# Tail of a top-32 cross-attention and ternary FFN kernel: last four tiles in other banks and on other engines, weights transposed by DMA, loads reordered

**Trace summary.** The page is one execution under the profiler, slowest core; times in us unless marked ns, Lnnn a source line. Parts: engine busy times, 40 slices in busy tenths (PEclk is TensorE's granted clock), DMA queues, the critical chain, the costliest instruction groups (busy, mean ns, idle before and its releaser), DMA issues. The chain is left out here.

```text
span 293.2 us, 5370 instructions
## 1 busy us (share of the span) xinstructions
PE 266.3 (91%) x1520; PEld 230.1 (78%) x1528; DVE 224.3 (76%) x968; ACT 223.4 (76%) x337; POOL 177.9 (61%) x243
## 2 busy tenths in 40 slices
PE   7799999999999899999999999989999999765644
PEld 7699998999787788788879787869788877453233
DVE  2563597897988898889988999798989889765351
ACT  2457768463679978996999699959997997396781
POOL 4104881600789669856985698559856766267610
PEclk9999999999999999999999999999999999999577
DMA  6971000002000320042004200520041007000411
GB/s 225 342 267 36 3 16 21 2 1 72 3 1 2 89 55 0 10 120 56 1 18 125 38 1 18 132 35 2 18 100 27 2 19 127 1 1 0 107 36 38
DMA packets 27245, 15.91 MB, mean 54 GB/s; under 512 B 18381, under 2 KB 26126, under 8 KB 27214
## 3 DMA queue, kind: packets, MB, share of 16 engines
q1 hardware_dynamic: 26510, 14.50, 19.1%
q0 software_dynamic: 272, 0.79, 0.9%
q10 hardware_dynamic: 432, 0.26, 0.3%
HBM read 9.77 MB, written 2.10 MB: 40 GB/s over the span
## 5 line engine op out<-in xcount | busy, mean ns | idle before, releaser
L396 PE MATMUL bank<-vo,pT 128*128 128x257 f32 (+1 forms) x416 | 99.2, 382 | 3.7 <-ACT pT L1090 3.7
L396 PEld LDWEIGHTS bank<-vo,pT 128*128 128x128 f32 (+1 forms) x416 | 75.8, 190 | 16.4 <-ACT pT L1090 7.0
L862 POOL TENSOR_TENSOR g<-g,b_bc 128x512 f32<-128x512 f32 x32 | 48.9, 1544 | 23.8 <-ACT g L1117 23.8
L1410 DVE MAX8 cand<-s_sb 128x8 f32<-128x50 f32 (+1 forms) x512 | 60.7, 201 | 2.7 <-ACT s_sb L1040 2.1
L244 PE MATMUL score<-k_high,q_low 128*128 128x400 f32 (+1 forms) x128 | 50.7, 396 | 0.0
L244 PE MATMUL score<-k_low,q_high 128*128 128x400 f32 (+1 forms) x128 | 44.3, 346 | 0.0
L244 PE MATMUL score<-k_high,q_high 128*128 128x400 f32 (+1 forms) x128 | 44.1, 344 | 0.0
L1090 ACT ACTIVATE pT<-bank 128x512 f32<-128x512 f32 x64 | 32.1, 517 | 8.4 <-PE bank L252 8.2
L1040 ACT ACTIVATE s_sb<-score 128x400 f32<-128x400 f32 x64 | 30.9, 504 | 6.5 <-PE score L244 6.4
L1445 DVE SCALAR_TENSOR_TENSOR e_all<-s_sb,best,e_all 128x1601 f32<-128x1601 f32 x16 | 33.9, 2117 | 1.8 <-ACT e_all L1082 1.7
L252 PE MATMUL bank<-ident,e_all 128*128 128x128 f32 (+1 forms) x208 | 31.6, 274 | 3.3 <-ACT pT L1090 1.7
(11 more groups left out here) (145 smaller groups left out, 507.4 us busy)
## 6 DMA issues: line engine op xcount, KB each, us to landing
x_in<-in_x SPq DMA_DIRECT2D x16, 128.0 KB, 2.3
w_sb<-in_L_ffn_w SPq DMA_DIRECT2D x2, 1024.0 KB, 13.1
x_res<-in_x SPq DMA_DIRECT2D x16, 128.0 KB, 2.4
out<-o_sb SPq DMA_DIRECT2D x16, 128.0 KB, 1.9
ctx_sb<-in_ctx SPq DMA_DIRECT2D x3, 512.0 KB, 6.3
b_bc<-in_L_ffn_b POOLq DMA_DIRECT2D x1, 512.0 KB, 8.4
w_q<-in_L_xattn_Wq SPq DMA_DIRECT2D x1, 256.0 KB, 3.1
w_k<-in_L_xattn_Wk ACTq DMA_DIRECT2D x1, 256.0 KB, 4.1
```

Of the source, the lines that this page charges most:

```text
L396: ins = pe.matmul(bank[:, 0:DV], pT[0:n, t % 2, b * P:(b + 1) * P], vo[0:n, b, :], start=(b == 0), stop=(b == SB - 1))
L862: pool.tensor_tensor(g[:, u, part], g[:, u, part], b1_bc[:, part], ALU.add).then_inc(biased, 1)
L1410: ins = dve.max(cand[:, t % 2, k:CAND:PIECES], s_sb[:, t % 2, k * PIECE:end])
```

**Starting point.**

| | before |
|---|---|
| median of 3 runs | 296.18 us (294.36 to 296.98) |
| the profiled execution, its own time | 295.05 us |
| its span in the trace | 293.2 us |
| TensorE (PE) busy | 266.3 us, 91% |
| VectorE (DVE) busy | 224.3 us, 76% |
| ScalarE (ACT) busy | 223.4 us, 76% |
| GpSimd (POOL) busy | 177.9 us, 61% |
| HBM read, written | 9.77 MB, 2.10 MB |

**Reference program.**

```python
# x (2048, 256), ctx (1601, 256), F = 1024, all float32
def read(query, mem):                       # top-32 attention, one head
    q, k, v = query @ Wq.T + bq, mem @ Wk.T + bk, mem @ Wv.T + bv
    scores = q @ k.T / sqrt(256)
    scores = keep the 32 largest of each row, the others -inf
    return softmax(scores) @ v @ Wo.T + bo

def bitlinear(x, w, b):                     # rows quantised to 8 bits, weights to -1, 0, 1
    x = x * rsqrt(mean(x * x) + 1e-5)
    s = 127 / max(abs(x));  xq = clip(round(x * s), -128, 127) / s
    t = 1 / mean(abs(w));   wq = clip(round(w * t), -1, 1) / t
    return xq @ wq.T + b

x = x + read(layernorm(x), ctx)
h = gelu(bitlinear(layernorm(x), w1, b1))   # (2048, 1024)
out = x + bitlinear(h, w2, b2)
```

**Change tried.**

- The four score banks get a second use: after the last scores of their chunk have been copied, the last tiles' y1 transposes, up and down products and y2 transposes go into them (group LATE).
- For tiles 12 to 15 VectorE evicts the up product with scale and bias in one instruction; before, ScalarE evicted it and GpSimd added the bias.
- For tiles 14 and 15 gelu, the maximum and the quantising go by halves of 512 columns, quantising with one half on ScalarE and one on VectorE; their hidden rows lie in the score copies. The evictions of transposed y2 are divided in the same way.
- The quantised rows of tiles 12 and 13 are transposed by TensorE; before by a DMA.
- The ternary weights are lowered to bf16 by ScalarE in one pass each and transposed by one DMA each; before by TensorE in 32 blocks with eight evictions.
- The context is loaded ahead of the first rows of x, and the FFN biases after the context.
- The order of the rounds is shifted on all engines: the scores of two chunks of the next odd tile and the first weight transposes of the odd tile before it move to the end of the previous round, "down" of the even tile moves to the end of the round, and the orders of VectorE, ScalarE, GpSimd and of the DMA issues are rewritten to match.

The diff, cut to its core (the lists of the rounds are left out, those of the end are kept):

```diff
-        banks = [stack.enter_context(nc.psum_tensor(f"bank{k}", [P, BANK], F32)) for k in range(4)]
-        EARLY, TURN, RESULT = (0, 1, 2, 3), (0, 1), (2, 3)
+        banks = [stack.enter_context(nc.psum_tensor(f"bank{k}", [P, BANK], F32)) for k in range(4)] + score
+        EARLY, TURN, RESULT, LATE = (0, 1, 2, 3), (0, 1), (2, 3), (4, 5, 6, 7)
...
-        w1T = sb("w1T", [P, DC, F], BF16)
-        w2T = sb("w2T", [P, FB, D], BF16)
+        w1T = sb("w1T", [P, FB, DC, P], BF16)
+        w2T = sb("w2T", [P, DC, FB, P], BF16)
...
+            elif k in LATE:
+                nc.tensor.wait_ge(s_copied, TILES * SC - SC + k - LATE[0] + 1)
...
+        def hidden_of(t):
+
+            return g[:, t % 2, :] if t < LAST else s_sb[:, t % 2, 0:F]
+
+        def sums_of(t):
+            u = t % 2 if t < LAST else 2 + t % 2
+            return slice(u, u + 1)
...
-            def turn_w1(k):
-
-                pe.wait_ge(ternary_ready, 1)
-                turn_blocks(("w1", k), TURN, [(w1_sb[:, k % 2 * 4 + i, k // 2 * P:(k // 2 + 1) * P], i * P) for i in range(4)])
-
...
-                turn_blocks(("y1", t), TURN, [(y1[:, u, c * P:(c + 1) * P], c * D + u * P) for c in range(DC)])
+                turn_blocks(("y1", t), LATE, [(y1[:, u, c * P:(c + 1) * P], c * D + u * P) for c in range(DC)])
...
-                    for k in range(4):
-                        wait_drained(pe, ("w1", k))
-                bank = fill(("up", t, h), RESULT)
+                    pe.wait_ge(weights_turned[0], 16)
+                bank = fill(("up", t, h), RESULT if t < LAST - 2 else LATE)
...
+                if t < LAST:
+                    pe.wait_ge(y2_ready, t + 1)
+                else:
+                    pe.wait_ge(last_raised[h], t - LAST + 1)
+                turn_blocks(("y2", t, h), LATE, [(y2_raised[:, t % 2, (h * 4 + k) * P:(h * 4 + k + 1) * P], k * P) for k in range(4)])
...
-                bank = fill(("out", t), RESULT)
+                    pe.wait_ge(weights_turned[1], 16)
...
             turn_y1_tile(14)
             up(14, 0)
             up(14, 1)
+            turn_y2(12, 0)
+            turn_y2(12, 1)
+            turn_y2(13, 0)
+            turn_y2(13, 1)
             turn_y1_tile(15)
+            down(12)
             up(15, 0)
             up(15, 1)
-            down(12)
             down(13)
             turn_y2(14, 0)
             turn_y2(14, 1)
-            down(14)
             turn_y2(15, 0)
             turn_y2(15, 1)
+            down(14)
             down(15)
 
         @block.sync
@@ -639,6 +623,16 @@
...
+            def turn_ffn_weights(k):
+
+                sp.wait_ge(weights_lowered, k + 1)
+                if k == 0:
+                    sp.dma_start_transpose(w1T[:, :, :, :].rearrange("p b c n -> p (b c) n"),
+                                           y2[:, :, :].rearrange("p a b -> p (a b)")).then_inc(weights_turned[0], 16)
+                else:
+                    sp.dma_start_transpose(w2T[:, :, :, :].rearrange("p c b n -> p (c b) n"),
+                                           o_sb[:, :, :].rearrange("p a b -> p (a b)").bitcast(BF16)).then_inc(weights_turned[1], 16)
...
-                if k == 1:
-                    load_x(0)
             sp.dma_start(ctx_sb[0:S_LAST, SB - 1, :], ctx_rows[(SB - 1) * P:S, :]).then_inc(ctx_in[(SB - 1) // CTX_PIECE], 16)
+            load_x(0)
             w_load("v", Wv, wvo_in)
...
+            def load_ffn_biases():
+
+                pool.wait_ge(ctx_in[(SB - 1) // CTX_PIECE], 16)
+                pool.dma_start(b1_bc[:, :], b1.partition_broadcast(P)).then_inc(ffn_bias_in, 16)
+                pool.dma_start(b2_bc[:, :], b2.partition_broadcast(P)).then_inc(ffn_bias_in, 16)
...
-            def take_w1(k):
-                b = k % 2 * 4
-                take(("w1", k), w1T[:, k // 2, b * P:(b + 4) * P], bank(("w1", k))[:, :], bias=unmagic_col[:, 0:1])
...
+            def lower_weights(k, w):
+
+                act.wait_ge(ternary_ready, k + 1)
+                dst = (y2, o_sb)[k]
+                dst = dst[:, :, :].rearrange("p a b -> p (a b)")
+                act.activation(dst if k == 0 else dst.bitcast(BF16), w[:, :, :].rearrange("p a b -> p (a b)"), ACT.Identity,
+                               bias=unmagic_col[:, 0:1]).then_inc(weights_lowered, 1)
...
+            def gelu_half(t, h):
+
+                part = hidden_of(t)[:, h * BANK:(h + 1) * BANK]
+                wait_drained(act, ("up", t, h))
+                act.activation(part, part, ACT.Gelu).then_inc(last_gelu[t % 2], 1)
...
+            def quantise_half(t, h):
+
+                u, part = t % 2, slice(h * BANK, (h + 1) * BANK)
+                act.wait_ge(last2_step[u], 6)
+                for k in range(2):
+                    wait_full(act, ("y2", t - 2, k))
+                act.activation(y2_raised[:, u, part], hidden_of(t)[:, part], ACT.Identity, scale=row2[:, t // 2 % 2, 5, u:u + 1],
+                               bias=magic_col[:, 0:1]).then_inc(last_raised[h], 1)
...
+            def hidden(t, h):
+
+                u, part = t % 2, slice(h * BANK, (h + 1) * BANK)
+                if t < LAST:
+                    dve.wait_ge(row1_step, (t // 2 + 1) * ROW1)
+                    dve.wait_ge(y2_ready, t - 1)
+                else:
+                    dve.wait_ge(last1_step[u], ROW1)
+                    dve.wait_ge(p_ready, t + 1)
+                src = wait_full(dve, ("up", t, h))
+                drain(dve.scalar_tensor_tensor(hidden_of(t)[:, part], src[:, :], row1[:, t // 2 % 2, 6, u:u + 1], b1_bc[:, part],
+                                               ALU.mult, ALU.add), ("up", t, h))
...
+            def gelu_max_half(t, h):
+
+                u = t % 2
+                at = 2 + 2 * u + h
+                dve.wait_ge(last_gelu[u], h + 1)
+                dve.tensor_reduce(g_max[:, at:at + 1], hidden_of(t)[:, h * BANK:(h + 1) * BANK], AX.X, ALU.max,
+                                  apply_absolute_value=True).then_inc(last_max[u], 1)
...
+            def quantise_half(t, h):
+
+                u, part = t % 2, slice(h * BANK, (h + 1) * BANK)
+                dve.wait_ge(last2_step[u], 6)
+                for k in range(2):
+                    wait_full(dve, ("y2", t - 2, k))
+                dve.tensor_scalar(y2_raised[:, u, part], hidden_of(t)[:, part], row2[:, t // 2 % 2, 5, u:u + 1], MAGIC,
+                                  ALU.mult, ALU.add).then_inc(last_raised[h], 1)
...
+            def take_y2(t, h):
+
+                if t >= 2:
+                    wait_full(dve, ("out", t - 2))
+                u = t % 2
+                src = wait_full(dve, ("y2", t, h))
+                drain(dve.tensor_scalar(y2T[:, u, h * 4:h * 4 + 4, :], src[:, :].rearrange("p (b n) -> p b n", b=4),
+                                        MAGIC, None, ALU.subtract), ("y2", t, h))
...
+            hidden(12, 0)
+            largest_count(15)
+            hidden(12, 1)
+            release(15)
+            hidden(13, 0)
+            attended(14)
             moments(14)
-            largest_count(15)
-            release(15)
             centre(14)
+            hidden(13, 1)
+            gelu_max(12)
             tile_spread_1(14)
-            gelu_max(12)
+            gelu_max(13)
             tile_scales_1(14)
-            gelu_max(13)
             quantise_1(14)
             attended(15)
             moments(15)
             centre(15)
             tile_spread_1(15)
+            hidden(14, 0)
+            hidden(14, 1)
             tile_scales_1(15)
             quantise_1(15)
-            gelu_max(14)
+            take_y2(12, 1)
+            gelu_max_half(14, 0)
+            gelu_max_half(14, 1)
+            take_y2(13, 1)
+            output(12)
+            hidden(15, 0)
+            hidden(15, 1)
             tile_spread_2(14)
+            output(13)
+            gelu_max_half(15, 0)
             tile_scales_2(14)
-            output(12)
             tile_spread_2(15)
-            output(13)
-            gelu_max(15)
+            gelu_max_half(15, 1)
+            quantise_half(14, 1)
             tile_scales_2(15)
+            quantise_half(15, 1)
+            take_y2(14, 1)
+            take_y2(15, 1)
             output(14)
             output(15)
 
```

More of the change, by code:

```diff
@@ L172, in build @@
         const_ready, ident_ready = sem("const_ready"), sem("ident_ready")
-        filled, drained = ([sem(f"{n}_{k}") for k in range(4)] for n in ("filled", "drained"))
+        filled, drained = ([sem(f"{n}_{k}") for k in range(8)] for n in ("filled", "drained"))
         wsum_ready, ternary_ready, wscale_step = sem("wsum_ready"), sem("ternary_ready"), sem("wscale_step")
@@ L193, in build @@
         biased = sem("biased")
+        last_gelu, last_max = ([sem(f"{n}_{u}") for u in range(2)] for n in ("last_gelu", "last_max"))
+        last_raised = [sem(f"last_raised_{h}") for h in range(2)]
+        weights_lowered, weights_turned = sem("weights_lowered"), [sem("weights_turned_0"), sem("weights_turned_1")]
```

(253 more changed lines are left out.)

318 lines of the change are left out of this document (135 added, 183 removed).

**After the run.** Change in run time: -3.0%.

The changed kernel takes 287.24 us, the median of 4 runs (286.94 to 287.55), against 296.06 us before (294.36 to 296.98). The ratio is 0.9696, with a 95% interval of 0.9661 to 0.9731: 3.0% faster, 8.8 us. The runs lie in three sessions, in which the kernel before had medians of 296.06, 296.01 and, beside the last two experiments, 297.67 us; of its seven runs there three were slow (298.6 to 299.3 us), the other four have a median of 296.1, and the two ratios given there come out only with the slow ones counted in.

The account below looks back on a forecast made before the run. TensorE was taken to bound start and rounds, a chain through all engines the end. The terms 3.2 + 1.2 + 5.2 + 1.0 - 1.0 made 9.6 us, so 286.6 us was forecast, range 280 to 293 us.

Parts of the forecast that it names:

- The 32 weight transposes off TensorE: Early part: moving the 32 transposes of the ternary weights off TensorE was to gain 3.2 us.
- the context load: Start: TensorE waits 1.74 us for a context piece; loading context ahead was to gain 1.2 us.
- work taken from TensorE counts nearly in full: Start and rounds: TensorE was taken as the bound, busy 39.44 of 40 us in the rounds.
- The new order of the rounds as the way to a slower kernel: Rounds: buffers free 2 us later in six rounds would lose 12 us, giving 299 us; chance of slower 0.08.
- Additions and gelu by halves: Tail: VectorE evicting with the bias was to gain 2.0 us for the additions, gelu by halves 0.5.
- Scales earlier: Tail: maxima done before the squares end were to let quantising start earlier, gaining 1.5 us.
- Quantising and evictions halved over two engines: Tail: halving quantising and the y2T evictions over two engines was to gain 0.6 us each.
- Fewer evictions on ScalarE ahead of the last tile: Before the tail: taking four tiles' evictions off ScalarE was to gain 1.0 us.
- more transposes and shuffled waits: 16 more transposes and the shuffled waits on VectorE were to take back 1.0 us.
- the terms that cancel: Sum: 1.0 us gained from evictions off ScalarE, and 1.0 taken back by 16 more transposes and shuffled VectorE waits.

Follow-up runs that it names:

- the last two experiments: Changed kernel with tile 14's old order put back (292.81 us), and with the up products of tiles 12 to 15 on ScalarE and GpSimd again (293.08 us).

**Why the prediction was right in its time and wrong in its parts.**

**Main cause.** The kernel is 8.8 us faster because of the tail. With the new tail alone on the old kernel it took 287.54 us, ratio 0.9747 (0.9691 to 0.9803). With everything new but the tail it took 296.27 us, ratio 1.0006 (0.9945 to 1.0067). Early loads, weight transposes and the new order of the rounds together come to nothing measurable. Inside the tail two things have to come together. Giving the up products of tiles 12 to 15 back to ScalarE and GpSimd took 5.8 us away (293.08 us). Leaving them on VectorE but putting back the order, in which VectorE finishes tile 14 ahead of releasing tile 15, took 5.6 us away (292.81 us). The two are not a sum: each alone loses about two thirds of the whole gain. With the old order tile 15's transposes start 3.7 us later, and without VectorE's evictions ScalarE takes them 2.3 us later (0.7 of it lost ahead of this stretch); in both the granted clock then falls (to 0.54 and 0.67) and the weighted sum's first eight matmuls take 3.3 us instead of 1.9.

The prediction gave 286.6 us as the sum of five terms.

- *The 32 weight transposes off TensorE give 3.2 us, and the context load 1.2 us, as work taken from TensorE counts nearly in full.* This step failed twice. First, TensorE isn't what binds where the transposes were taken out. With the new loads and the DMA transposes alone, TensorE waits 2.83 us for VectorE to release tile 0, where it waited 0.19 after 24 of the 32 transposes. The exponentials of tile 0, ahead of all weight transposes, start 2.0 us earlier (36.86 against 38.83) and those of tile 3, behind them, 2.7 us (76.06 against 78.71). So the loads gave about 2.0 us and the transposes about 0.7. This kernel took 292.41 us, 3.6 less than before, where 4.4 were counted. Second, under the change's own order of the rounds the early gain is lost: the full change took 287.24 us, the new tail alone 287.54. A round of two tiles takes 29.1 us instead of 28.5, and five of them give 3.2 us back. In all four traces with the old order a round takes 28.4 to 28.5 us, two of them with the new early part; in all four with the new order, all with the new early part, 29.1.

TensorE's timeline where it first takes tile 0's weights, in the kernel before and with the early part alone:

```profile
46.41 0.66 PE L252 MATMUL bank<-ident,e_all 128*128 128x128 f32 x4 [0.19 <-DVEq L1484]
```

```profile
44.45 0.66 PE L253 MATMUL bank<-ident,e_all 128*128 128x128 f32 x4 [2.83 <-DVEq L1471]
```

- *The new order of the rounds as the way to a slower kernel, 2 us a round.* Named as a risk, it occurred: TensorE's waits for VectorE's release grew, and waits for GpSimd's rows, which the prediction did not name, came in. Its size was 0.6 us a round, 3.2 us in all, where the sum had 1.0 us for this and 16 more transposes together. With the old order of the rounds kept, and all else as changed, the kernel took 285.51 us. That is 1.7 us better than the change, a difference that the intervals do not settle; the 2.1 us between the two traces at tile 15's exponentials (245.2 and 247.3) point the same way.
- *Additions and gelu by halves, 2.5 us.* Right: from the start of quantising tile 15's rows to the end of its squares the traces show 8.98 us before and 6.29 after, 2.7 us. Of these, 2.55 us lie between the first eviction and the end of gelu (4.61 and 2.06 us). TensorE's clock is not the cause: it was 0.50 from 272 to 276 us before, and 1.00 from 266 to 274 in the changed kernel, yet from quantised rows to first eviction it is 2.5 us before and 2.7 after.
- *Scales earlier, 1.5 us, as the maxima are done before the squares end.* Right in size: squares to quantising fell from 3.84 to 2.01 us, 1.8 us. But the last maximum ran from 275.12 us, after the squares had ended at 274.93.
- *Quantising and evictions halved over two engines, 1.2 us.* Wrong: nothing came of it. From the start of quantising to the end of the last result it is 6.31 us before and 6.29 after. The halves do save 0.4 us (0.82 instead of 1.23 us), and tile 15's transposes no longer stand behind tile 14's down product, 0.6 us more. But that product now stands behind them: both down products, 16 matmuls, are made in one run of 3.04 us, the first of them at half clock, and 2.0 us of it lie after tile 15's last eviction (ended 280.58), where it was 1.1 us before. The halved eviction saves nothing, since it ends 0.8 us after the transposes in both kernels.

The timeline of the changed kernel's last microseconds, and under it its stretch from 278 to 282 us, with a granted clock of 0.52:

```profile
275.80 3.98 PE L265 MATMUL score<-ident,y_raised 128*128 128x128 f32 x16 [2.82 <-ACT y_raised L1171]
...
279.57 3.04 PE L447 MATMUL score<-w2T,y2T 128*128 128x256 bf16 x16
279.89 0.69 DVE L1629 TENSOR_SCALAR y2T<-score 128x512 bf16<-128x512 f32 x1 [1.32 <-PE score L265]
```

```profile
278.00:282.00 4.00, 4.00 (x20) 3.22 (x20) 1.64 (x3) 1.02 (x2) 0.00 (x0) 0.52 0.02 4
```

- *Fewer evictions on ScalarE ahead of the last tile, 1.0 us, less 1.0 for more transposes and shuffled waits.* Too small. The stretch from tile 15's exponentials to its attention output gave 2.7 us. The prediction looked at ScalarE's load alone. What starts the stretch is VectorE's release of tile 15. Before, VectorE first waited for tile 14's sum and normalised it, and TensorE waited for the release until 257.51 us.

The timeline of before, VectorE's order and the two that wait for it:

```profile
252.97 0.17 DVE L1494 RECIPROCAL inv_sum<-bank 128x1 f32<-128x1 f32 x1 [0.46 <-PE bank L396]
...
257.52 1.09 PE L252 MATMUL bank<-ident,e_all 128*128 128x128 f32 x8 [1.00 <-DVEq L1484]
...
259.60 0.58 ACT L1090 ACTIVATE pT<-bank 128x512 f32<-128x512 f32 x1
```

In the changed kernel the same transposes start at 254.97 and ScalarE evicts them from 256.30 on, 3.3 us earlier. Counted from tile 15's exponentials, the transposes start 1.9 us sooner, and ScalarE takes them another 0.8 us sooner. The order frees the transposes; the evictions off ScalarE leave it free to take them.

So the time, off by 0.6 us, was met with luck, because two errors cancel in part. Early part and rounds were taken 3.8 us too high at the mark of tile 15's exponentials (4.4 forecast, 0.6 in the trace). The tail was taken too low: 5.2 us forecast, net of the terms that cancel, and 7.2 us in the trace. Together they make 7.8 us in the trace where 9.6 were forecast.

What stays open is which shift in the order of the rounds makes them longer. The trace names added waits of 2.2 us for GpSimd's rows and VectorE's release, but no run put one of the shifts back by itself, and none had the new order without the new early part. Nor did a run take away the halves, the second use of the score banks, or TensorE's transposes for tiles 12 and 13 alone: the shares of the halves are read from the traces.

**What to carry to other kernels.**

Work taken from the busiest engine counts only where that engine's own work, and not another's release, sets the time: look at the next wait. A gain made ahead of a long run of rounds is kept only if the rounds keep their length: compare the time of one round in both traces, and test the new order apart from the new work. For a tail, follow what releases the last tile before counting which engine is spared. Moving work to a third engine paid here only together with an order that puts the release ahead of what only the end needs.

**What was not expected of the hardware.**

- A long wait of TensorE cost twice. After 3.44 us of waiting, in the kernel with tile 14's old order, the granted clock fell to 0.54 over 258 to 262 us, a mixture of the two levels, 2.4 and 1.2 GHz. Eight 128x128 float32 transposes took 1.97 us instead of 1.04, and eight matmuls of 128x257 took 3.32 instead of 1.91. This makes 2.3 us on top of the 3.7 us of delay. The Trainium skill, "TensorE: Matmul & The Clock Gate", section "What's actually happening", says that a gate lets through only some of the clock's pulses, by how busy TensorE has been; this trace agrees, with 0.54 after the wait of 3.44 us and 1.00 in the four microseconds before 258 us.
- Some VectorE instructions stretch while GpSimd adds. With the additions back on GpSimd, VectorE's quantising of tile 15's rows (128x256) took 1.19 us during an addition; in the changed kernel, where GpSimd was idle by then, it took 0.34. The Trainium skill, "SBUF — State Buffer", section "Who interferes with whom", says that the two engines share a pair of ports, and that when a VectorE instruction runs in a mode that takes both of its ports, whichever engine issues first holds the pair for its whole instruction while the other is blocked. The rows agree with a block: the stretched instruction ended at 273.72 us, 0.15 after GpSimd's addition. Which mode VectorE was in no run shows.
- One DMA transposes 128x2048 bf16 values, a whole ternary matrix, in 4.4 us from issue to landing. This was never waited for: no wait of TensorE in the changed kernel names it.
